# Centre taps of a causal convolution made in the projection's PSUM bank, with a new order of convolutions and steps

### What is the reference?

```python
def mamba2(x, W_in, conv_w, conv_b, dt_bias, A_log, Dskip, norm_w, W_out):
    z, xBC, dt = jnp.split(x @ W_in.T, [D_INNER, D_INNER + CONV_DIM], axis=-1)
    xBC = jax.nn.silu(depthwise_causal_conv(xBC, conv_w, conv_b))   # 4 taps per channel
    xs, Bm, Cm = jnp.split(xBC, [D_INNER, D_INNER + D_STATE], axis=-1)
    dt = jax.nn.softplus(dt + dt_bias)
    A = -jnp.exp(A_log)
    xh = xs.reshape(b, l, NHEADS, HEADDIM)
    y = ssd(xh * dt[..., None], dt * A, Bm, Cm)       # state space scan in chunks of 128
    y = (y + Dskip[:, None] * xh).reshape(b, l, D_INNER) * jax.nn.silu(z)
    y = y * jax.lax.rsqrt(jnp.mean(y * y, axis=-1, keepdims=True) + EPS) * norm_w
    return y @ W_out.T
...
x = x + mamba2(ln(x), forward) + mamba2(ln(x)[:, ::-1], reverse)[:, ::-1]
x = x + quantised_x(ln(x)) @ quantised_w.T + bias     # blocks of 32, fp6 grid
```

### What does the change do?

`IN_BANK` is 21: for the first 21 convolutions, in the new set order the same tiles as the projections, ScalarE makes the centre tap in place in the projection's PSUM bank. The first VectorE tap reads its sum there and writes it to SBUF. The bank is free for the next projection when that tap is done (`tap1_done`), no longer when `take_x` is; projections rotate over four banks instead of three, and the halo projection moves to bank 7. The sets are convolved in the order 0, 1, 2, 3, 4 instead of 0, 1, 3, 2, 4; set 2 gets the second half of the own space, which set 4 takes over once set 2 has been turned. GpSimd makes three centres, all of set 4, instead of seven. All four lists of steps are new.

```diff
-CONV_SETS = (0, 1, 3, 2, 4)
+CONV_SETS = (0, 1, 2, 3, 4)
...
-POOL_CENTERS = {11, 13, 15, 17, 19, 21, 23}
+POOL_CENTERS = {21, 23, 25}
+
+
+IN_BANK = len(PROJECTED)
...
-        proj_bank = lambda i: banks[2 + i % 3]
-        dt_bank, halo_bank, state_bank, wide_bank = banks[5], banks[6], banks[6], banks[7]
+        proj_bank = lambda i: banks[(2, 3, 4, 6)[i % 4]]
+        dt_bank, halo_bank, state_bank, wide_bank = banks[5], banks[7], banks[6], banks[7]
...
+        def light_conv(s):
+
+            return cvl[:, s] if s < 2 else cvo[:, 1, 0:JL]
+
...
+        def sum_in(k, which):
+
+            return proj_bank(k)[:] if k < IN_BANK and which == 1 else conv_of(k)
...
-                eng.wait_ge(halo_taken, 2)
+                if j == JC:
+                    eng.wait_ge(halo_taken, 2)
...
-            if s < LIGHT:
-
-                need(eng, lb_turned, s - 1)
-                need(eng, lx_turned, (s - 1) * Q)
-            else:
+            if s in (LIGHT - 1, LIGHT):
...
+            elif s == LIGHT + 1:
+
+                eng.wait_ge(lb_turned, LIGHT)
+                eng.wait_ge(lx_turned, LIGHT * Q)
...
-                take(proj_bank(i), x_taken, i + 1)
+                take(proj_bank(i), tap1_done, i + 1)
...
+                if which == 1 and k < IN_BANK:
+                    room_for(dve, k)
-                v.scalar_tensor_tensor(conv_of(k), raw_of(k, shift_of(k, which)), tap_weight(k, which), conv_of(k),
+                v.scalar_tensor_tensor(conv_of(k), raw_of(k, shift_of(k, which)), tap_weight(k, which), sum_in(k, which),
...
+                if k < IN_BANK:
+
+                    a.activation(proj_bank(k)[:], proj_bank(k)[:], ACT.Identity, scale=tap_weight(k, PAD),
+                                 bias=c("conv_b", k, 1)).then_inc(act_center_made, 1)
+                    return
```

VectorE's list between the light weights and the first scaling of the own segment:

```diff
-        light_weight weigh weigh tap1 tap2 tap1 tap2 tap2 tap1
-        weigh tap2 tap1 weigh tap1 weigh tap0 tap1 tap1 tap2 weigh tap2 weigh tap2 take_parts weigh tap2 tap0
-        take_state tap1 tap1 tap1 weigh tap1 weigh tap2 weigh weigh tap2 tap1 tap2 xs_dt
+        light_weight weigh weigh tap2 tap2 tap2 weigh tap2 weigh tap2 weigh tap0 weigh tap2 tap2 weigh weigh
+        tap0 weigh weigh take_state take_parts tap1 weigh tap1 tap1 weigh tap1 tap2 tap1 xs_dt
```

More of the change, by code:

```diff
@@ L101 @@
     "tensor": """
[L102 to L111, removed]
@@ L112 @@
-        diag_t diag_m from_state front_x front_e to_state from_state diag_t turn_u diag_m out_proj from_state
-        diag_t diag_m turn_u turn_u out_proj out_proj turn_u out_proj turn_qd turn_qd ffn ffn turn_qd turn_qd
-        ffn ffn""",
-    "vector": """
[L116 to L122, removed]
-        weigh tap2 tap1 weigh tap1 weigh tap0 tap1 tap1 tap2 weigh tap2 weigh tap2 take_parts weigh tap2 tap0
[L124 to L134, removed]
@@ L135 @@
-    "scalar": """
[L136 to L146, removed]
+        turn_xn turn_xn project_x project_x turn_xn project_x turn_xn project_x project_x project_x project_x
@@ new lines @@
+        project_x project_dt turn_xn project_x turn_xn project_dt project_x project_x project_dt turn_xn
+        project_x turn_xn project_x turn_weights project_x project_dt turn_xn project_x project_x project_x
+        project_x turn_lb project_x turn_lx project_x project_x project_z project_halo project_z turn_lx
+        cumulate project_z project_z turn_lx turn_lx turn_lb light_state light_state turn_lx light_state
+        light_state turn_lx turn_lx turn_lb light_state turn_lx light_state turn_lx light_state turn_lx
@@ new lines @@
+        light_state turn_parts turn_lx turn_lx light_state light_state front_e front_x light_state light_state
+        turn_ob front_x make_g front_e from_state to_state front_x diag_t diag_m front_x from_state diag_t
+        front_e to_state diag_m front_e from_state front_e diag_t to_state diag_m from_state turn_ob front_x
+        front_x diag_t diag_m make_g to_state front_e front_x from_state diag_t diag_m front_e diag_t front_x
+        from_state to_state diag_m from_state front_e to_state diag_t turn_u diag_m out_proj diag_t from_state
@@ new lines @@
+        diag_m turn_u turn_u out_proj out_proj turn_u out_proj turn_qd turn_qd ffn ffn turn_qd turn_qd ffn ffn""",
+    "vector": """
+        statistics group_shift statistics group_shift take_lo weight_low take_lo statistics group_shift tap1
+        tap2 tap1 take_lo tap2 take_lo statistics tap1 tap1 tap2 own_front group_shift weight_round tap1
+        statistics tap2 tap2 tap0 weight_round take_lo tap1 weight_round group_shift tap1 take_lo weight_round
+        weight_round weight_round tap2 tap1 tap1 tap2 tap2 tap1 tap2 take_lo take_lo tap1 tap2 tap1 take_dt
+        own_front abs_dt tap1 soften tap1 soften own_front soften soften tap1 soften tap0 soften take_lo
+        soften tap1 soften tap2 soften tap1 tap1 soften tap2 soften constants soften soften soften tap1
+        sum_later sum_later sum_later sum_later sum_later tap0 sum_later tap2 tap1 tap1 take_sums tap2
+        light_weight weigh weigh tap2 tap2 tap2 weigh tap2 weigh tap2 weigh tap0 weigh tap2 tap2 weigh weigh
+        tap0 weigh weigh take_state take_parts tap1 weigh tap1 tap1 weigh tap1 tap2 tap1 xs_dt take_state
+        xs_dt make_m tap2 new_state tap0 decayed_yo tap1 make_y tap2 make_m tap2 decayed_yo xs_dt tap2 tap2
+        new_state tap0 tap0 make_y make_m decayed_yo new_state make_m make_y xs_dt xs_dt make_m decayed_yo
+        xs_dt make_y make_m decayed_yo make_y new_state make_m xs_dt decayed_yo new_state make_y make_u
+        decayed_yo make_m xs_dt make_y new_state make_u x2_sum x2_stats x2_aggr decayed_yo make_u make_y
+        round_norm round_amax round_scale x2_sum x2_stats make_u x2_aggr round_inv round_div x2_sum round_exp
+        x2_stats round_norm x2_aggr round_amax round_magic round_scale round_tie round_inv round_norm
+        round_add round_div round_sub round_exp x2_sum round_amax x2_stats round_magic x2_aggr round_scale
+        round_tie round_inv round_add round_div round_sub round_norm round_amax round_scale round_exp
+        round_inv round_magic round_div round_tie round_exp round_magic round_add round_tie round_sub
+        round_add tail_out round_sub tail_out tail_out tail_out""",
@@ new lines @@
+    "scalar": """
+        weight_high take_hi weight_high take_hi take_x center tap0_mul take_x center take_hi weight_high
+        tap0_mul take_hi weight_high take_x take_x center center take_x tap0_mul center take_x light_pad
+        take_x tap0_mul center take_x center center tap0_mul take_hi take_x take_hi center silu_light tap0_mul
+        take_x exp_alog take_hi center light_pad take_x take_hi take_x center center tap0_mul take_x take_x
+        center center take_weights exp_dt tap0_mul take_x tap0_mul take_hi center tap0_mul take_x take_x
+        center take_x take_lb center take_x center center silu_light take_x take_z take_x take_halo center
+        center exp_coef tap0_mul take_z take_z tap0_mul take_lb silu_light first_state take_z tap0_mul
+        own_back tap0_mul take_lb tap0_mul tap0_mul tap0_mul center silu_own center tap0_mul decays take_ob
+        skip decays center decays tap0_mul square decays scale_u silu_own square decays take_ob square scale_u
+        skip decays scale_u square decays scale_u square decays take_uT square square take_uT take_uT square
+        take_uT take_xdT take_xdT take_xdT take_xdT""",
@@ L147 @@
     "gpsimd": """
         fills group_rstd normalise group_rstd normalise weight_low group_rstd normalise tap0_add weight_low
[L149 to L157, removed]
@@ L158 @@
-        add_bias add_bias""",
+        tap0_add group_rstd weight_low normalise tap0_add group_rstd tap0_add weight_scale normalise
+        weight_scale weight_scale weight_scale tap0_add tap0_add tap0_add tap0_add tap0_add tap0_add parts
+        tap0_add parts tap0_add parts parts parts tap0_add tap0_add tap0_add tap0_add pool_center pool_center
+        pool_center tap0_add decayed_inputs decay_state decay_state decayed_inputs gate tap0_add rms_mean
+        tap0_add rms_pow decayed_inputs decay_state gate rms_mean rms_pow gate decayed_inputs rms_mean rms_pow
@@ L159 @@
+        decay_state norm_u norm_u gate decayed_inputs rms_mean norm_u rms_pow decay_state gate norm_u rms_mean
+        rms_pow decayed_inputs decay_state gate rms_mean rms_pow gate rms_mean rms_pow tail_var tail_pow
+        add_bias gate rms_mean rms_pow tail_var tail_pow add_bias tail_var tail_pow dequant_mul tail_var
+        tail_pow dequant_mul dequant_mul dequant_mul add_bias add_bias""",
 }
@@ L448, in raw_of @@
             return rawl[:, s, j, shift:shift + SEG] if s < LIGHT else rawo[:, j, shift:shift + SEG]
+        def light_conv(s):
+            return cvl[:, s] if s < 2 else cvo[:, 1, 0:JL]
         def conv_of(k):
             s, j = CONVS[k]
-            return cvl[:, s % 2, j, :] if s < LIGHT else cvo[:, s - LIGHT, j, :]
```

(13 more changed lines are left out.)

### Where does the old version spend its time?

How to read it: one execution, slowest core, us unless ns; L and a number is a source line. 1 busy time by engine, 2 the same in 40 slices (tenths; PEclk the granted TensorE clock), 3 DMA queues, 4 the chain that set the end, 5 groups by cost and what they waited for, 6 DMA issues and landing times.

```text
span 171.7 us, 2711 instructions; the slowest of 8 cores (169.0 to 171.8 us)
## 1 busy us (share of the span) xinstructions
PE 145.0 (84%) x808; PEld 107.7 (63%) x808; DVE 136.2 (79%) x268; ACT 103.0 (60%) x161; POOL 113.7 (66%) x129
## 2 busy tenths in 40 slices
PE   7939569997989889997465999999999999995383
PEld 2427448986967668753233767777877768973262
DVE  2353578999799997979998789998468594889971
ACT  2054698589846888598885893439995423221110
POOL 1672999999941338579646207997678997844441
PEclk9996999999999997899999699999999999999969
DMA  4999800000000000000000000000000000000002
GB/s 129 214 296 317 298 32 2 4 2 2 0 4 0 0 0 2 0 0 4 0 0 0 0 0 4 0 0 4 0 4 0 0 0 4 2 0 0 0 32 92
DMA packets 3262, 6.21 MB, mean 36 GB/s; under 512 B 560, under 2 KB 1840, under 8 KB 3248
## 3 DMA queue, kind: packets, MB, share of 16 engines
q1 hardware_dynamic: 3248, 6.04, 11.7%
HBM read 5.52 MB, written 0.52 MB: 35 GB/s over the span
## 4 chain that ended last, share of the span: by engine, by line
PE 63%; issue 16%; POOL 9%; DVE 6%; ACT 3%; POOLq 0%; DVEq 0%; ACTq 0%
PE bank L554 20%; PE bank L754 7%; PE bank L679 5%; PE bank L730 4%; PE bank L670 3%; PE bank L738 3%; PE bank L580 2%; PE bank L704 2%; PE bank L619 2%; PE bank L617 2%; PE bank L718 2%; PE bank L746 2%; PE bank L713 2%; PE bank L721 2%; POOL trs L1451 2%
## 5 line engine op out<-in xcount | busy, mean ns | idle before, releaser
L960 DVE SCALAR_TENSOR_TENSOR space_b<-space_a,cb,space_b 128x512 f32<-128x512 f32 x33 | 30.7, 956 | 1.8 <-ACT space_b L1228 1.7
L960 DVE SCALAR_TENSOR_TENSOR space_o<-rawo,cb,space_o 128x512 f32<-128x512 f32 x29 | 22.7, 811 | 0.7 <-POOL space_o L1388 0.7
L554 PE MATMUL bank<-xnh,wih 128*128 128x512 f32 x42 | 18.3, 436 | 3.5 <-DVE xnl L870 1.5
L1396 POOL TENSOR_TENSOR space_b<-space_b,tap 128x512 f32<-128x512 f32 x12 | 16.8, 1401 | 6.5 <-DVE space_b L960 3.3
L679 PE MATMUL bank<-space_x,btl 128*128 128x512 f32 x24 | 12.9, 635 | 5.3 <-DVE space_x L989 3.7
L554 PE MATMUL bank<-xnh,wil 128*128 128x512 f32 x42 | 17.3, 412 | 0.0
L554 PE MATMUL bank<-xnl,wih 128*128 128x512 f32 x42 | 17.1, 407 | 0.0
L1278 ACT ACTIVATE space_a<-bank 128x512 f32<-128x512 f32 x16 | 9.1, 597 | 10.1 <-PE bank L721 9.0
L754 PE MATMUL bank<-space_x,space_a 128*128 128x64 f32 x128 | 15.2, 272 | 0.0
L754 PEld LDWEIGHTS bank<-space_x,space_a 128*128 128x128 f32 x128 | 15.0, 192 | 0.0
L1396 POOL TENSOR_TENSOR space_o<-space_o,tap 128x512 f32<-128x512 f32 x7 | 10.2, 1465 | 6.8 <-DVE space_o L960 5.8
(11 more groups left out here) (196 smaller groups left out, 417.3 us busy)
## 6 DMA issues: line engine op xcount, KB each, us to landing
space_x<-x_light SPq DMA_DIRECT2D x2, 512.0 KB, 9.3
space_o<-w_in_t SPq DMA_DIRECT2D x2, 384.0 KB, 6.4
cb<-cblock SPq DMA_DIRECT2D x1, 640.0 KB, 10.9
space_x<-x_light SPq DMA_DIRECT2D x2, 256.0 KB, 3.2
space_o<-w_in_t SPq DMA_DIRECT2D x1, 512.0 KB, 8.8
xo<-x_own SPq DMA_DIRECT2D x1, 512.0 KB, 11.3
wo<-w_out_t SPq DMA_DIRECT2D x1, 512.0 KB, 10.0
out<-space_a SPq DMA_DIRECT2D x4, 128.0 KB, 1.7
```

The lines of the kernel that those rows point to most:

```text
L554: done = pe.matmul(place, left[a](kk), right[b](kk), start=(at == 0), stop=(at == len(pairs) - 1))
L960: v.scalar_tensor_tensor(conv_of(k), raw_of(k, shift_of(k, which)), tap_weight(k, which), conv_of(k), ALU.mult, ALU.add).then_inc(done, 1)
L1396: g_.tensor_tensor(conv_of(k), conv_of(k), tap[:, i % 2, :], ALU.add).then_inc(pool_conv_done, 1)
```

### What were the times without the change?

| what | value |
|---|---|
| median of 3 runs | 173.74 us |
| the profiled execution's own time | 174.18 us |
| its span on the core shown | 171.7 us |
| busy: TensorE / VectorE / ScalarE / GpSimd | 145.0 / 136.2 / 103.0 / 113.7 us |
| taps of the light sets on VectorE (L960, `space_b`) | 33 of 956 ns each |

### What happened to the run time?

Change in run time: -6.6%.

The kernel became faster: its undisturbed runs took 161.84 and 162.96 us (mean 162.4) against a median of 173.78 us before, a ratio of 0.9345 with a 95% interval of 0.9284 to 0.9406, so 11.4 us less. Two further runs, 182.22 and 185.89 us, are left out: in each, two or all four cores of one die were granted a clock of only 0.78 to 0.80 and ended some 20 us later than the other die.

What follows compares the result with a forecast made beforehand. The prediction took VectorE's convolution taps to bound the kernel where the change acts, TensorE waiting behind: 3.2 us from taps plus 2 from order, less 1.3 for banks, about 3.9 net, giving 169.8 us, range 166.0 to 174.0.

Steps and rivals of the forecast that it cites:

- What bounds the stage: From 80 to 100 us: VectorE's taps bind; 6.54 us of TensorE idle time on the path await the third light Silu.
- What the order is worth: Third light segment convolved ahead of the own one: takes 2 us of TensorE's remaining idle time.
- What a tap gains: VectorE's first tap reading its sum from PSUM: 743 ns instead of 956 on SBUF alone.
- the 15 light first taps: First taps of the light segments on VectorE: 15 x 0.213 = 3.2 us saved.
- The other side of the same collision: SBUF taps on VectorE stretch when GpSimd adds, 956 ns against 740 clean; no effect on GpSimd was given.
- the eight more taps: VectorE's list: eight more taps ahead of the light weights, 15 instead of 25 behind; no separate cost given.
- Two gains added up: Separate gains summed: 3.2 us from VectorE's taps and 2 us of TensorE idle time from the order.
- Banks freed late: Projection banks held until VectorE has read them, a fourth bank making up part: 1.3 us given back.
- stalled projections: TensorE's projections stall on queued first taps, some 0.3 us for each of 21, ending near 176 us; slower: chance 0.23.

### Why the prediction had the right sign and the wrong size

- **What bounds the stage: right about the path, too narrow about the idle time.** The forecast put the 6.5 us that TensorE idled between 80 and 100 us down to the Silu of the third light segment, which stood behind the own convolution. In the trace of the kernel before, TensorE waited 1.9 us of them for this Silu, 3.7 us for VectorE's weighing of light tiles, which stood behind taps in VectorE's list, and 1.0 us for a copy on ScalarE. The change moved both out of the way: the Silu ends at 74.8 us instead of 93.7, 0.4 us of the waits for the weighing are left, and TensorE's idle time in the stretch is 1.1 us. This is the main cause of the 11.4 us: TensorE's gaps are filled, because the states of the light segments no longer wait behind the own convolution. Putting the Silu back behind the own segment's, with everything else of the change kept, took 174.22 us, and TensorE waited 9.2 us for it alone.
- **What the order is worth: the term that was mis-sized.** The forecast took 2 us of the 6.5 us of idle time for the order and gave no reason for that share. Measured, the idle time in the stretch fell by 5.4 us and over the whole span by 8.9 (26.8 to 17.9), and the late Silu alone cost 11.8 us.
- **What a tap gains: right for the tap.** The forecast was 743 ns instead of 956. It measured 741. All 62 taps together fell from 53.4 to 49.5 us on VectorE, 3.9 us, where 3.2 were forecast for the 15 light first taps.
- **The other side of the same collision: put at nothing.** The forecast counted what GpSimd does to VectorE's taps and not what the taps do to GpSimd. GpSimd is busy 19.3 to 19.5 of the 20 us from 20 to 40 in both kernels, and its early chain, the normalising of the inputs and the scaling of weights, ends with the weights that TensorE turns (transposes). With sums read from PSUM its normalisations of 128x256 fell from 781 to 609 ns (light) and from 1,130 to 893 (own). With the centres back in SBUF and the new order kept, the own ones took 1,127 again, the chain ended 5.8 us later on the core shown, TensorE stood still for 3.6 us at the turned weights, and the kernel took 174.45 us. The forecast also charged nothing for the eight more taps that VectorE now makes ahead of the light weights. Nothing had to be paid, as these weights came at 67.5 us against 67.3; but that was luck, since it hung on the gain on GpSimd that the forecast did not see.
- **The clock: not in the forecast.** That standstill costs more than its length. With the centres back in SBUF, five of the eight cores show the wait of 3.6 us, and these five had a granted clock of 0.51 to 0.66 in the 10 us behind it. On the other three it had fallen earlier, to 0.61 to 0.74 from 40 to 50 us, after a stop of 2.0 us between 35 and 38 us, and they show no such wait. After the change all eight had 1.00 from 40 to 60 us. The run that delayed GpSimd alone separates the delay from the clock. On a core that kept its clock, GpSimd's early chain ended 3.9 us later than on the same core after the change and the light weights came 3.6 us later (68.97 against 65.36). On the core whose clock fell to 0.50 for the next 10 us, the chain ended 6.1 us later and the light weights came 10.3 us later (75.38 against 65.08), so 4.2 us were added behind it.
- **Two gains added up: the sum's form was wrong.** The forecast added 3.2 us for the taps and 2 us for the order. Each of the two, taken away alone, takes all of it: 174.45 us with the centres back in SBUF, 174.22 us with the Silu late. Each one alone, put into the kernel before with its old lists, is no gain: 176.25 us with the order, 196.09 us with the centres in the banks for nine tiles and no fourth bank. The order makes the time behind 67 us shorter; the banks and the fitted lists keep the time ahead of 67 us as short as it was, although eight more taps now stand there. No run has the new lists alone.
- **Banks freed late: charged, but not paid.** The forecast took off 1.3 us, and named stalled projections as the strongest risk. The risk is real: with the banks alone in the old lists, TensorE waited 12.9 us for first taps. With the new lists and a fourth bank the trace of the slowest core shows one such wait, of 0.7 us.

Ruled out by runs: ScalarE's wait for the room of the third light set. Added to the changed kernel it cost 0.9 us on ScalarE and the time was 162.79 us; taken away from the kernel with centres in SBUF, it left the time at 174.60 us. Delaying GpSimd alone cost 7.8 us (170.23 us), of the 12.0 that the centres in SBUF cost. Part of the other 4.2 us is that the delay was smaller: GpSimd's early chain ended 3.5 us later in the median of the cores, against 5.0 with the centres in SBUF. On the one core where it ended 6.1 us later, the light weights came 10.3 us later; with the centres in SBUF three cores whose chain ended 5.8 to 6.0 us later had them 11.7 to 11.9 us later. What is left between these has no run of its own. The candidates are the longer taps between 50 and 70 us, VectorE's waits for ScalarE's centres (4.1 us from 48 to 72 us), banks released by the copy instead of the first tap, and the clock, which stayed low on more cores.

### What carries over to other kernels?

When two engines slow each other, count both sides, and look first at the one that is full: here GpSimd alone, its early chain 3.5 us later in the median of the cores, cost 7.8 us of the time. A reordering and the resource change that makes it affordable are one change: removing either took back all of it, so their gains can't be added. And a delay that makes TensorE stand still can cost more than its length, by the clock granted afterwards: 4.2 us more on the core where it fell, nothing on one where it stayed.

### What did the runs show of the hardware?

- VectorE's taps and GpSimd's operations lengthen each other when both of a tap's inputs lie in SBUF. With its sum in PSUM the tap took 741 to 744 ns in all three groups of the kernel after; the later taps on SBUF alone averaged 972 in the light room, the longest 1,778. In the run with the banks alone, where VectorE often waited, four own normalisations took 2.18 us together, against 4.48 in the kernel before.
- The Trainium skill, "SBUF — State Buffer", section "Who interferes with whom", says that a VectorE instruction with two SBUF inputs contends with a GpSimd instruction that reads SBUF, and that one with at most one SBUF input doesn't, outside the 2-port modes. The traces agree: 741 ns against 972, and 609 against 781 on the other engine.
- ScalarE made a centre of 128x512 in place in PSUM in 776 ns on average, against 808 ns from SBUF to SBUF; a copy from PSUM to SBUF took 602. In place in the bank is hardly faster; what it bought was on other engines.
- The same program, with the same three additions more on GpSimd, ran with full clock on one core and with 0.50 on another, after TensorE had stood still for 2.11 and 3.19 us. The length of the stop alone does not decide it: with the centres back in SBUF, stops of 2.0 us were followed by 0.50 on three cores. The Trainium skill, "TensorE: Matmul & The Clock Gate", section "HAM oscillation — how this bites in real kernels", tells of waits that bring the clock to its lower level so that what follows starts slow. The trace of the core that waited 3.19 us agrees, with 0.50 in the stretch behind its wait.
